# Graph layer of a graph network: four jobs of four head maps a unit in place of two jobs of eight

## The chip, the cores and the metric

The kernel runs on the eight cores of one Trainium2 chip. The batch of 128 graphs is cut into eight equal parts, and each core works on its sixteen graphs alone, with its own copy of the weights. The metric is the device time of the slowest core in microseconds (us).

## The reference, cut to what matters

`x` holds 128 graphs of 128 nodes with 256 features each, and `adj` a mask of 128 by 128 for every graph. Three attention layers come first, and then the graph layer that the change touches. Each layer's result is added to its input and normalised over the features:

```python
for i in range(3):
    x = layernorm(x + attention(x, adj, Wq, Wk, Wv, Wo, bo))      # 4 heads of 64
x = layernorm(x + graph_layer(x, adj, ...))                        # 8 heads of 32

def graph_layer(embs, score_mask, ...):
    m = embs @ map_w.T + map_b
    n = m / norm of each head's 32 features
    cos = n_head @ n_head.T                    # per head, 128 x 128
    cos_adj = (cos, masked, > 0.1)
    q, k = m @ q_w.T + q_b, m @ k_w.T + k_b
    p = softmax(masked(q_head @ k_head.T / sqrt(32))) * keep
    adj = cos_adj * p                          # the gates
    values = embs @ gcn_map_w.T + gcn_map_b
    out = relu((adj @ values_head) @ gcn_W.T / (adj.sum(-1) + 1))
```

All is computed in fp32. The projections split each operand into a high and a low part and add three products.

## The kernel before, in words

A **unit** is a pair of graphs; a core has eight (`UNITS`, numbered 0 to 7). Each engine runs one list of instructions in the order in which its block of the code issues them, and waits on semaphores. There is no scheduler: the order is written out by hand. In the graph layer it stands in one loop per engine, `for step in range(2, UNITS + 3)`, in which four units are at work in turn: `cur = step - 2` has its scores and gates computed, `new = cur + 1` its queries, keys and normalised rows, `ahead = cur + 2` its transposed input and its map and value rows, and `old = cur - 1` its output.

PSUM is two tensors of four banks. `WORK` serves the transposes and projections, `SCORE` the score products alone. A unit's eight heads are two **halves** of four heads. `job(u, half)` issues on TensorE (PE) the products of four heads and both graphs: for each graph and each head `r` the scores `q k` into the first half of bank `r` of `SCORE`, and then the cosines `n n` into the second half of it (line 694 of the profile). Head `r` of a half stands in partitions `32 r` to `32 r + 31` of its operands, so the four heads of a job read four different strips of 32 rows. Each fp32 product is two passes, and so two MATMUL records, in the profile.

For each head `r` of the half, VectorE (DVE) then does `job_maxima` (L1247: mask, and negated maximum, one instruction for each graph), ScalarE (ACT) `graph_exps` (L978: exponentials and row sums, the same), and DVE `job_gates` (L1258: multiply by "cosine above 0.1", and gate sums, the same). PE then transposes the gates (`transpose_gates`, L471 with probs_all) into `WORK` bank 2 and 3, DVE and ACT copy one bank each (`gates_low` L1266, `gates_high` L986), and PE multiplies them with the values (`gated_values` L725). ACT copies the result (`out_copy`), PE transposes it back (`transpose_out` L735), and DVE scales it (`output_rows` L1288).

`job` may not write `SCORE` before all gates of the half before are done: `pe.wait_ge(job_gate, 4 * (2 * u + half))`, where `job_gate` counts heads. It tells DVE that it has ended by `job_psum`, which counts jobs. `output_scale` (three small instructions from L1273 on), `statistics` (L1127, L1132), `map_value_rows` (L1223), `graph_xt_lo` (L1213) and `head_squares` (L1232) are DVE's other work. `transpose_n` (L471 with n_rows) brings the normalised rows to PE's layout and waits for `output_rows` of the unit `old`; ACT copies its result (`graph_n`, L969), and `transpose_gates(cur, 0)` waits for that copy, since both use the same banks. GpSimd (POOL) has its own list: squares, normalised rows, output sums and the end of the layernorm. SyncE only issues transfers.

## Time and profile before

| | |
|---|---|
| median of three runs | 397.36 us (396.97 to 412.63) |
| profiled execution | 396.85 us |
| its span, slowest core | 395.1 us (cores 391.7 to 395.1) |
| busy: PE, DVE, ACT, POOL | 342.8, 273.3, 253.8, 142.8 us |
| graph jobs (L694) | first at 247.1 us, last at 375.6 us |
| mean granted TensorE clock, slowest core | 0.920 |
| share of PE on the chain that ended last | 77% |

The profiled execution lasts 1.75 us longer than its span, for what lies around the span. A busy share is a mean over the whole span; the graph layer is the last third of it. "Idle before" beside an instruction is the time in which its engine had nothing running, and the name behind the arrow is the instruction that released it. The granted clock is 1.0 at 2.4 GHz and 0.5 at 1.2 GHz.

### The profile page before, as it was taken

The page shows a single profiled execution, that of the slowest core. Times are in us where ns is not written, and L with a number is a line of the kernel's source. Part 1 is how long each engine was busy: PE and PEld are TensorE (multiplying, and loading weights), DVE is VectorE, ACT ScalarE, POOL GpSimd, SP SyncE. Part 2 cuts the span into 40 slices and gives each one's busy share as a digit, 9 for nine tenths or more (in the row PEclk, how much of TensorE's full clock was granted, in tenths as well). Part 3 has the DMA queues.
Part 4 walks back from the last instruction along what each step waited for, and adds up shares of the span by engine and source line. Part 5 has one row for each costly group of instructions (what it writes and reads, how often), then busy time and mean ns, then how long its engine had stood idle before and what let it go on. Part 6 is the DMA issues. An engine that isn't in the chain of part 4 may idle for free.

```text
span 395.1 us, 11341 instructions; the slowest of 8 cores (391.7 to 395.1 us)
## 1 busy us (share of the span) xinstructions
PE 342.8 (87%) x4028; PEld 308.4 (78%) x4028; DVE 273.3 (69%) x1312; ACT 253.8 (64%) x941; POOL 142.8 (36%) x211
## 2 busy tenths in 40 slices
PE   6999999999999999999999868788887778885552
PEld 5999999999999999999999756666666666764441
DVE  3467888667788867666757742667777786786664
ACT  1477777777776777677757731557566664766641
POOL 1244655455566544233344340213123132232121
PEclk9999999999999999999999996888989898889555
DMA  7900000130000005000000000000000000000001
GB/s 179 270 21 2 2 2 3 24 100 0 2 2 2 2 16 151 2 2 3 2 2 2 2 2 0 2 2 2 2 2 28 2 30 2 27 19 12 30 27 53
DMA packets 11959, 10.17 MB, mean 26 GB/s; under 512 B 2944, under 2 KB 11904, under 8 KB 11904
## 3 DMA queue, kind: packets, MB, share of 16 engines
q1 hardware_dynamic: 11904, 9.46, 8.4%
q8 instruction: 32, 0.52, 0.5%
q14 instruction: 23, 0.19, 0.2%
HBM read 7.36 MB, written 2.10 MB: 24 GB/s over the span
## 4 chain that ended last, share of the span: by engine, by line
PE 77%; DVE 12%; ACT 6%; issue 3%; DMA 1%; DVEq 0%; SPq 0%; ACTq 0%
PE psum L439 46%; PE psum L471 8%; PE psum L538 6%; PE psum L694 6%; PE psum L515 6%; DVE probs_all L1258 4%; ACT probs_all L978 3%; DVE probs_all L1247 2%; PE psum L735 2%; DMA raw_w<-in_attn_w 1%; DVE probs_t_all L1266 1%; DVE bn L1127 1%; ACT qt L943 1%; PE psum L725 1%; PE psum L555 1%
## 5 line engine op out<-in xcount | busy, mean ns | idle before, releaser
L978 ACT ACTIVATE probs_all<-probs_all,neg_max 128x128 f32<-128x128 f32 x128 | 49.7, 391 | 42.4 <-DVE neg_max L1247 42.4
L864 ACT ACTIVATE probs_all<-probs_all,neg_max 128x128 f32<-128x128 f32 x192 | 74.1, 390 | 1.6 <-DVE neg_max L1087 1.6
L323 POOL TENSOR_TENSOR probs_all<-probs_all,rcp 128x512 f32<-128x512 f32 x24 | 25.0, 1040 | 92.1 <-DVE rcp L1097 92.1
L344 POOL TENSOR_SCALAR x_rows<-y_sum,neg_mean,rstd 128x256 f32<-128x256 f32 x62 | 38.9, 635 | 27.1 <-ACT rstd L890 26.6
L1087 DVE CUSTOM_DVE_ANT_0 probs_all<-psum,attn_mask 128x128 f32<-128x128 f32 x192 | 42.3, 286 | 0.0
L1247 DVE CUSTOM_DVE_ANT_0 probs_all<-psum,graph_mask 128x128 f32<-128x128 f32 x128 | 29.4, 287 | 16.4 <-PE psum L694 16.4
L864 ACT ACTIVATION_READ_ACCUMULATOR probs_all<-probs_all,neg_max 128x1 f32 x192 | 36.3, 189 | 0.0
L1258 DVE SCALAR_TENSOR_TENSOR probs_all<-psum,probs_all 128x128 f32<-128x128 f32 x128 | 31.0, 286 | 6.7 <-ACT probs_all L978 6.1
L881 ACT ACTIVATE ot_hi<-psum 128x512 fp32r<-128x512 f32 x24 | 14.3, 596 | 32.2 <-PE psum L538 32.2
L471 PE MATMUL psum<-ident,probs_all 64*128 64x64 f32 x640 | 29.0, 233 | 4.6 <-DVE probs_all L1258 2.7
L332 POOL TENSOR_TENSOR x_keep<-x_rows,bias_rows 128x512 f32<-128x512 f32 x24 | 31.3, 1303 | 4.7 <-DMA bias_rows<-in_attn_bo 3.2
L1106 DVE COPY probs_t_all<-psum 128x512 f32<-128x512 f32 x24 | 16.6, 691 | 23.0 <-PE psum L471 23.0
L471 PEld LDWEIGHTS psum<-ident,probs_all 64*128 64x128 f32 x640 | 24.4, 145 | 8.8 <-issue 3.8
L694 PE MATMUL psum<-kt,qt 32*128 32x128 f32 x256 | 13.4, 329 | 20.5 <-DVE probs_all L1258 20.5
L439 PE MATMUL psum<-xt_hi,w_hi 128*128 128x256 f32 x128 | 28.0, 301 | 1.8 <-DVE w_lo L1142 1.1
L439 PE MATMUL psum<-xt_hi,g_hi 128*128 128x256 f32 x128 | 29.3, 312 | 0.0
L694 PEld LDWEIGHTS psum<-kt,qt 32*128 32x128 f32 x256 | 10.1, 211 | 23.3 <-issue 13.3
L439 PE MATMUL psum<-xt_lo,g_hi 128*128 128x256 f32 x128 | 27.0, 294 | 0.0
L403 POOL TENSOR_TENSOR y_sum<-scaled,x_rows 128x512 f32<-128x512 f32 x7 | 9.0, 1290 | 49.4 <-DVE scaled L1288 49.4
L439 PE MATMUL psum<-xt_hi,g_lo 128*128 128x256 f32 x128 | 26.9, 293 | 0.0
L515 PE MATMUL psum<-kt,qt 64*128 64x128 f32 x384 | 26.7, 279 | 0.0
L1097 DVE RECIPROCAL rcp<-row_sum 128x4 f32<-128x4 f32 x48 | 8.5, 177 | 25.8 <-ACT probs_all L864 25.8
(120 smaller groups left out, 1015.6 us busy)
## 6 DMA issues: line engine op xcount, KB each, us to landing
x_rows<-in_x SPq DMA_DIRECT2D x8, 256.0 KB, 5.5
raw_w<-in_attn_w SPq DMA_DIRECT2D x2, 1024.0 KB, 9.0
out<-x_rows SPq DMA_DIRECT2D x8, 256.0 KB, 2.1
raw_w<-in_gcn_w SPq DMA_DIRECT2D x1, 1024.0 KB, 7.6
raw_w<-in_attn_w SPq DMA_DIRECT2D x2, 256.0 KB, 5.8
raw_w<-in_attn_w SPq DMA_DIRECT2D x1, 512.0 KB, 6.9
bias_rows<-in_attn_bo SPq DMA_DIRECT2D x3, 128.0 KB, 3.9
mask_words<-in_adj SPq DMA_DIRECT2D x8, 32.0 KB, 5.6
```

The costliest lines, as they stand in the source:

```text
L323: pool.tensor_tensor(probs[s][:, 0], probs[s][:, 0], rcp[s][:, 0:H].unsqueeze(2).to_broadcast([P, H, N]), ALU.mult).then_inc(probs_ready[0 ...
L332: pool.tensor_tensor(x_keep[s][:].rearrange("p (b f) -> p b f", b=GB), x_rows[:, it % NT, s], bias_rows[:].unsqueeze(1).to_broadcast([P, G ...
L344: last = pool.tensor_scalar(x_rows[:, it % NT, s, b], y_sum[s][:, b * D:(b + 1) * D], neg_mean[s][:, b:b + 1], rstd[s][:, b:b + 1], ALU.ad ...
L439: last = pe.matmul(dst, left[a](c), right[b](c), start=(k == 0), stop=(k == n - 1))
L471: return pe.transpose(psum[s][:, bank + a, o * HP:(o + 1) * HP], rows[half], ident[half, half])
L515: last = pe.matmul(psum[s][:, SC0 + r, o:o + N], qt[s][rows, c, b * N:(b + 1) * N], kt[s][rows, c, b * N:(b + 1) * N], start=True, stop=True)
L694: last = pe.matmul(SCORE[:, r, o + b * N:o + (b + 1) * N], left[s][rows, half, nodes], right[s][rows, half, nodes], start=True, stop=True)
L864: last = act.activation(probs[s][:, b, h, :], probs[s][:, b, h, :], ACT.Exp, scale=-1.0, bias=neg_max[s][:, b * H + h:b * H + h + 1], accu ...
L978: last = act.activation(job_probs[half][:, b, r], job_probs[half][:, b, r], ACT.Exp, scale=-1.0, bias=neg_max[half][:, b * 4 + r:b * 4 + r ...
L1087: last = dve.tensor_tensor_reduce(probs[s][:, r, h, :], psum[s][:, SC0 + r, h * N:(h + 1) * N], attn_mask[:, it % NT, s, h % GB], 1.0, FAR ...
L1247: last = dve.tensor_tensor_reduce(job_probs[half][:, b, r], SCORE[:, r, b * N:(b + 1) * N], graph_mask[:, t, s, b], 1.0, FAR, ALU.add, ALU ...
L1258: last = dve.scalar_tensor_tensor(job_probs[half][:, b, r], SCORE[:, r, o:o + N], THRESHOLD, job_probs[half][:, b, r], ALU.is_gt, ALU.mult ...
```

## The change

Each half's job is cut in two: `job(u, half, p)` computes the heads `2p` and `2p + 1` alone, in two of the four banks of `SCORE`. It waits only for the gates of the same two banks in the half before (`4 * (2 * u + half) - 2 + 2 * p`). `job_psum` now counts four jobs a unit, and DVE waits for it ahead of every second head. The lists of PE, DVE and ACT are written in a new order, in which a unit's first two jobs are issued during the unit before it. The number of products, of maxima, exponentials and gates stays as it was. POOL's list is not touched. The hunk of ScalarE's list is left out of the diff; in it each pair of `graph_exps` stands together, `gates_high(cur, 0)` moves to the end of the step, and `inverse_norms` and `out_copy` stand between the pairs.

```diff
--- before.py
+++ after.py
@@ -675,21 +675,21 @@
                             last = transpose_half(0, 2, c * GB + b, n_rows[s][:, b, c * P:(c + 1) * P], a)
                 last.then_inc(g_n_psum, 1)
 
-            def job(u, half):
+            def job(u, half, p):
 
                 s = u % 2
-                if half == 0:
+                if (half, p) == (0, 0):
                     pe.wait_ge(g_q_ready, u + 1)
                     pe.wait_ge(g_k_ready, u + 1)
                     pe.wait_ge(g_n_ready, u + 1)
                 if (u, half) == (0, 0):
                     pe.wait_ge(y_ready[1], LAST + FULL)
                 else:
-                    pe.wait_ge(job_gate, 4 * (2 * u + half))
+                    pe.wait_ge(job_gate, 4 * (2 * u + half) - 2 + 2 * p)
                 for left, right, o in ((qt, kt, 0), (m_rows, m_rows, GB * N)):
                     for b in range(GB):
                         nodes = slice(b * N, (b + 1) * N)
-                        for r in range(4):
+                        for r in (2 * p, 2 * p + 1):
                             rows = slice(r * DK, (r + 1) * DK)
                             last = pe.matmul(SCORE[:, r, o + b * N:o + (b + 1) * N], left[s][rows, half, nodes],
                                              right[s][rows, half, nodes], start=True, stop=True)
@@ -778,35 +778,40 @@
 
 
             graph_transpose_x(1)
+            job(0, 0, 0)
             graph_map_value(1, 0)
             graph_map_value(1, 1)
+            job(0, 0, 1)
 
             for step in range(2, UNITS + 3):
                 ahead, new, cur, old = step, step - 1, step - 2, step - 3
-                if cur < UNITS:
-                    job(cur, 0)
                 if old >= 0:
                     transpose_gates(old, 1)
                 if new < UNITS:
                     graph_project_q(new)
+                if cur < UNITS:
+                    job(cur, 1, 0)
                 if old >= 0:
                     gated_values(old)
                 if new < UNITS:
                     graph_project_k(new)
-                if ahead < UNITS:
-                    graph_transpose_x(ahead)
                 if cur < UNITS:
-                    job(cur, 1)
+                    job(cur, 1, 1)
                 if old >= 0:
                     transpose_out(old)
                 if ahead < UNITS:
-                    graph_map_value(ahead, 0)
+                    graph_transpose_x(ahead)
                 if new < UNITS:
                     transpose_n(new)
-                if ahead < UNITS:
-                    graph_map_value(ahead, 1)
                 if cur < UNITS:
                     transpose_gates(cur, 0)
+                if new < UNITS:
+                    job(new, 0, 0)
+                if ahead < UNITS:
+                    graph_map_value(ahead, 0)
+                    graph_map_value(ahead, 1)
+                if new < UNITS:
+                    job(new, 0, 1)
 
 
         @block.scalar
@@ -937,7 +942,7 @@
                 if u < 2:
                     act.wait_ge(scores_psum[s], LAST + FULL)
                 else:
-                    act.wait_ge(job_psum, 2 * u - 2)
+                    act.wait_ge(job_psum, 4 * u - 4)
                 act.wait_ge(g_q_psum, u + 1)
                 for c in range(DC):
                     last = act.activation(qt[s][:, c, :], WORK[:, 0, c * GB * N:(c + 1) * GB * N], ACT.Identity,
@@ -1020,40 +1025,37 @@
...
@@ -1235,10 +1237,11 @@
             def job_maxima(u, half, r):
 
                 t, s = unit(u)
+                if r % 2 == 0:
+                    dve.wait_ge(job_psum, 4 * u + 2 * half + r // 2 + 1)
                 if r == 0:
                     if (u, half) == (0, 0):
                         dve.wait_ge(graph_mask_ready, NT * STREAMS)
-                    dve.wait_ge(job_psum, 2 * u + half + 1)
                     if u > 0:
                         dve.wait_ge(gates_psum, 2 * (u - 1) + half + 1)
                     else:
@@ -1353,52 +1356,54 @@
 
 
             graph_xt_lo(1)
+            job_maxima(0, 0, 0)
+            job_maxima(0, 0, 1)
             map_value_rows(1, 0)
 
             for step in range(2, UNITS + 3):
                 ahead, new, cur, old, older = step, step - 1, step - 2, step - 3, step - 4
-                if new < UNITS:
-                    map_value_rows(new, 1)
-                if cur < UNITS:
-                    job_maxima(cur, 0, 0)
-                    job_maxima(cur, 0, 1)
-                if old >= 0:
-                    gates_low(old, 1)
-                if new < UNITS:
-                    head_squares(new)
                 if cur < UNITS:
                     job_maxima(cur, 0, 2)
                     job_maxima(cur, 0, 3)
+                if new < UNITS:
+                    map_value_rows(new, 1)
+                if old >= 0:
+                    gates_low(old, 1)
+                if cur < UNITS:
                     job_gates(cur, 0, 0)
                     job_gates(cur, 0, 1)
+                    job_maxima(cur, 1, 0)
+                    job_maxima(cur, 1, 1)
+                if new < UNITS:
+                    head_squares(new)
                 if old >= 0:
                     output_scale(old)
                 if cur < UNITS:
                     job_gates(cur, 0, 2)
+                    job_gates(cur, 0, 3)
+                    job_maxima(cur, 1, 2)
+                    job_maxima(cur, 1, 3)
+                if old >= 0:
+                    output_rows(old)
+                if ahead < UNITS:
+                    graph_xt_lo(ahead)
+                if cur < UNITS:
+                    job_gates(cur, 1, 0)
+                    job_gates(cur, 1, 1)
+                if new < UNITS:
+                    job_maxima(new, 0, 0)
+                    job_maxima(new, 0, 1)
+                if cur < UNITS:
+                    gates_low(cur, 0)
                 if step == 2:
                     statistics(LAST, 1)
                 if older >= 0:
                     statistics(ATTN_ITS + older // STREAMS, older % STREAMS)
                 if cur < UNITS:
-                    job_gates(cur, 0, 3)
-                if ahead < UNITS:
-                    graph_xt_lo(ahead)
-                if cur < UNITS:
-                    job_maxima(cur, 1, 0)
-                    job_maxima(cur, 1, 1)
-                if old >= 0:
-                    output_rows(old)
-                if cur < UNITS:
-                    job_maxima(cur, 1, 2)
-                    job_maxima(cur, 1, 3)
-                    job_gates(cur, 1, 0)
+                    job_gates(cur, 1, 2)
+                    job_gates(cur, 1, 3)
                 if ahead < UNITS:
                     map_value_rows(ahead, 0)
-                if cur < UNITS:
-                    job_gates(cur, 1, 1)
-                    gates_low(cur, 0)
-                    job_gates(cur, 1, 2)
-                    job_gates(cur, 1, 3)
             finish_rows(UNITS - 1)
```

On **TensorE**, in the steady loop, around the transposes of a unit's first gates (the last L471 row) and the next unit's first job. Before:

```order
L471 MATMUL psum<-ident,n_rows 128x64 x8
L439 MATMUL psum<-g_hi,xt_hi 128x512 x2
L439 MATMUL psum<-g_lo,xt_hi 128x512 x2
L439 MATMUL psum<-g_hi,xt_lo 128x512 x2
L471 MATMUL psum<-ident,probs_all 128x64 x16
L694 MATMUL psum<-kt,qt 128x128 x8
L694 MATMUL psum<-m_rows 128x128 x8
```

And now:

```order
L471 MATMUL psum<-ident,n_rows 128x64 x8
L471 MATMUL psum<-ident,probs_all 128x64 x16
L694 MATMUL psum<-kt,qt 128x128 x4
L694 MATMUL psum<-m_rows 128x128 x4
L439 MATMUL psum<-g_hi,xt_hi 128x512 x2
L439 MATMUL psum<-g_lo,xt_hi 128x512 x2
L439 MATMUL psum<-g_hi,xt_lo 128x512 x2
```

The map products (L439) stood ahead of the gate transposes and stand behind them now, and the job of sixteen products has become one of eight; its second part follows the map products.

On **VectorE**, in the steady loop, around a job's last maxima (the rows of the kind ISA; each has a second record, which writes the maximum, and four pairs are a pair of heads). Before:

```order
L1258 SCALAR_TENSOR_TENSOR probs_all,gate_sum<-psum,probs_all 128x128 x2
L1127 BN_STATS bn<-y_sum 128x6 x2
L1132 BN_AGGR mean_var<-bn 128x2 x2
L1258 SCALAR_TENSOR_TENSOR probs_all,gate_sum<-psum,probs_all 128x128 x2
L1213 TENSOR_TENSOR xt_lo<-psum,xt_hi 128x2x4x64
L1247 ISA probs_all,neg_max<-psum,graph_mask 128x128
```

And now, where the first gates of a unit's second half are made:

```order
L1291 SCALAR_TENSOR_TENSOR scaled<-psum,total 128x512
L1215 TENSOR_TENSOR xt_lo<-psum,xt_hi 128x2x4x64
L1261 SCALAR_TENSOR_TENSOR probs_all,gate_sum<-psum,probs_all 128x128 x4
L1250 ISA probs_all,neg_max<-psum,graph_mask 128x128
L1250 ISA neg_max 128x1
```

The gates of a pair of banks are now followed at once by the maxima of the next half in the same banks, with nothing between them; before, another operation stood between. This is so at three of a unit's four jobs; at the fourth one copy of map rows (L1225) stands between.

## Rows read from the trace of the kernel before

**Rows 1.** Windows: stretch, length, busy us of PE, PEld, DVE, ACT, POOL; clock; DMA.

```profile
0.00:240.00 240.00, 231.80 (x2608) 218.34 (x2608) 167.10 (x684) 164.16 (x586) 106.21 (x152) 0.99 0.12 33
...
299.20:316.60 17.40, 13.84 (x184) 11.35 (x185) 13.37 (x79) 11.24 (x45) 5.04 (x8) 0.90 0.05 17
309.00:310.00 1.00, 1.00 (x9) 1.00 (x6) 0.88 (x8) 0.33 (x2) 0.00 (x0) 0.50 0.00 0
```

**Rows 2.** Timeline of TensorE: start us, length us, instruction, count [idle before <-releaser].

```profile
299.22 0.73 PE L694 MATMUL psum<-kt,qt 32*128 32x128 f32 x16 [1.72 <-DVE probs_all L1258]
299.74 0.66 PE L694 MATMUL psum<-m_rows 32*128 32x128 f32 x16
300.32 0.71 PE L471 MATMUL psum<-ident,probs_all 64*128 64x64 f32 x16
300.96 0.51 PE L439 MATMUL psum<-xt_hi,g_hi 128*128 128x256 f32 x2
...
302.58 1.08 PE L725 MATMUL psum<-probs_t_all,map_value 128*32 128x128 f32 x32
303.60 0.50 PE L439 MATMUL psum<-xt_hi,g_hi 128*128 128x256 f32 x2
...
306.35 0.46 PE L471 MATMUL psum<-ident,x_rows 64*128 64x64 f32 x8 [1.07 <-ACT kt L952]
307.57 0.73 PE L694 MATMUL psum<-kt,qt 32*128 32x128 f32 x16 [0.76 <-DVE probs_all L1258]
...
312.60 0.73 PE L439 MATMUL psum<-g_hi,xt_hi 128*128 128x512 f32 x2
...
314.18 0.72 PE L471 MATMUL psum<-ident,probs_all 64*128 64x64 f32 x16
...
351.26 0.73 PE L694 MATMUL psum<-kt,qt 32*128 32x128 f32 x16 [1.72 <-DVE probs_all L1258]
...
367.60 1.24 PE L694 MATMUL psum<-kt,qt 32*128 32x128 f32 x16 [1.72 <-DVE probs_all L1258]
```

**Rows 3.** Timeline of VectorE, one unit and the last; the same columns.

```profile
297.54 0.69 DVE L1266 COPY probs_t_all<-psum 128x512 f32<-128x512 f32 x1 [1.54 <-PE psum L471]
...
298.99 0.69 DVE L1223 TENSOR_TENSOR map_value<-psum,row_bias 128x512 f32<-128x512 f32 x1
300.45 0.29 DVE L1247 CUSTOM_DVE_ANT_0 probs_all<-psum,graph_mask 128x128 f32<-128x128 f32 x1 [0.78 <-PE psum L694]
...
301.30 0.69 DVE L1266 COPY probs_t_all<-psum 128x512 f32<-128x512 f32 x1
301.90 0.68 DVE L1232 TENSOR_REDUCE head_sq<-square 128x16 f32<-128x512 f32 x1
...
304.46 0.43 DVE L1273 TENSOR_TENSOR total<-gate_sum,row_sum 128x16 f32<-128x16 f32 x1
...
305.95 0.75 DVE L1127 BATCH_NORM_STATS2 bn<-y_sum 128x6 f32<-128x256 f32 x2
...
307.01 0.29 DVE L1258 SCALAR_TENSOR_TENSOR probs_all<-psum,probs_all 128x128 f32<-128x128 f32 x1
...
369.75 0.29 DVE L1247 CUSTOM_DVE_ANT_0 probs_all<-psum,graph_mask 128x128 f32<-128x128 f32 x1 [2.29 <-PE psum L694]
...
373.07 0.17 DVE L1273 TENSOR_TENSOR total<-gate_sum,row_sum 128x16 f32<-128x16 f32 x1
...
382.41 0.29 DVE L1258 SCALAR_TENSOR_TENSOR probs_all<-psum,probs_all 128x128 f32<-128x128 f32 x1
```

**Rows 4.** Timeline of TensorE in an attention layer: a score group and its successor.

```profile
100.23 1.11 PE L515 MATMUL psum<-kt,qt 64*128 64x128 f32 x16
101.27 1.10 PE L538 MATMUL psum<-probs_t_all,v_rows 128*64 128x128 f32 x16
```

**Rows 5.** Timeline of ScalarE: the copy of the transposed normalised rows.

```profile
312.71 0.60 ACT L969 ACTIVATE m_rows<-psum 128x512 f32<-128x512 f32 x1 [1.40 <-PE psum L471]
```

**Rows 6.** Timeline of TensorE ahead of the first graph job.

```profile
242.55 0.70 PE L439 MATMUL psum<-g_hi,xt_hi 128*128 128x512 f32 x2 [1.50 <-DVE xt_lo L1213]
```

More of the change, by code:

```diff
@@ L1022, in _ @@
                 ahead, new, cur, old, oldest = step, step - 1, step - 2, step - 3, step - 5
+                if cur < UNITS:
+                    graph_exps(cur, 0, 0)
+                    graph_exps(cur, 0, 1)
+                if 0 <= old < UNITS:
+                    gates_high(old, 1)
+                if step == 3:
+                    rstd_of(LAST, 1)
                 if 0 <= oldest < UNITS - 1:
                     rstd_of(ATTN_ITS + oldest // STREAMS, oldest % STREAMS)
-                if 0 <= old < UNITS:
-                    gates_high(old, 0)
-                if step == 3:
-                    rstd_of(LAST, 1)
-                if cur < UNITS:
-                    graph_exps(cur, 0, 0)
-                if 0 <= old < UNITS:
-                    gates_high(old, 1)
-                if new < UNITS:
-                    inverse_norms(new)
-                if cur < UNITS:
-                    graph_exps(cur, 0, 1)
                 if new < UNITS:
@@ L1040, in _ @@
                     graph_exps(cur, 0, 2)
+                    graph_exps(cur, 0, 3)
+                if new < UNITS:
+                    inverse_norms(new)
+                if 0 <= old < UNITS:
+                    out_copy(old)
                 if new < UNITS:
@@ L1043, in _ @@
                 if cur < UNITS:
-                    graph_exps(cur, 0, 3)
+                    graph_exps(cur, 1, 0)
+                    graph_exps(cur, 1, 1)
                 if ahead < UNITS:
                     graph_xt_hi(ahead)
-                if 0 <= old < UNITS:
-                    out_copy(old)
-                if cur < UNITS:
-                    graph_exps(cur, 1, 0)
-                    graph_exps(cur, 1, 1)
                 if new < UNITS:
@@ L1056, in _ @@
                     graph_exps(cur, 1, 3)
+                    gates_high(cur, 0)
             rstd_of(ATTN_ITS + (UNITS - 1) // STREAMS, (UNITS - 1) % STREAMS)
@@ L1359, in _ @@
                 ahead, new, cur, old, older = step, step - 1, step - 2, step - 3, step - 4
-                if new < UNITS:
-                    map_value_rows(new, 1)
-                if cur < UNITS:
-                    job_maxima(cur, 0, 0)
-                    job_maxima(cur, 0, 1)
-                if old >= 0:
-                    gates_low(old, 1)
-                if new < UNITS:
-                    head_squares(new)
                 if cur < UNITS:
@@ L1377, in _ @@
                     job_gates(cur, 0, 2)
+                    job_gates(cur, 0, 3)
[8 more added lines that the diff above has]
+                    job_gates(cur, 1, 1)
+                if new < UNITS:
+                    job_maxima(new, 0, 0)
+                    job_maxima(new, 0, 1)
+                if cur < UNITS:
+                    gates_low(cur, 0)
                 if step == 2:
@@ L1382, in _ @@
                 if cur < UNITS:
-                    job_gates(cur, 0, 3)
-                if ahead < UNITS:
-                    graph_xt_lo(ahead)
-                if cur < UNITS:
-                    job_maxima(cur, 1, 0)
-                    job_maxima(cur, 1, 1)
-                if old >= 0:
-                    output_rows(old)
-                if cur < UNITS:
-                    job_maxima(cur, 1, 2)
-                    job_maxima(cur, 1, 3)
-                    job_gates(cur, 1, 0)
+                    job_gates(cur, 1, 2)
+                    job_gates(cur, 1, 3)
                 if ahead < UNITS:
                     map_value_rows(ahead, 0)
-                if cur < UNITS:
-                    job_gates(cur, 1, 1)
-                    gates_low(cur, 0)
-                    job_gates(cur, 1, 2)
-                    job_gates(cur, 1, 3)
             finish_rows(UNITS - 1)
```

## The prediction

> **What bounds the kernel now.** I read the windows first. In the attention layers TensorE (PE) is busy 231.80 of 240 us, at a granted clock of 0.99; in a unit of the graph layer it is busy 13.84 of 17.40 us and VectorE (DVE) 13.37, ScalarE 11.24, at a clock of 0.90 [rows 1]. No engine bounds this part: waits between engines do, and only they are touched. From the timeline of PE, the first job of unit 3 starts at 299.22, that of unit 6 at 351.26: 17.35 us a unit [rows 2]. The waits then have to be found one by one. On DVE, the copy of gates waits 1.54 us for PE's transposes, which stand behind slow map products, and the maxima wait 0.78 us for a job [rows 3]. On PE, the job waits 1.72 and 0.76 us for the last gates, and the input transposes 1.07 us for the keys [rows 2]. So gates, job and maxima are in series: nothing else can fill `SCORE` meanwhile.
>
> The price of that loop: DVE's last gate of a half gives way to the next operation at 298.99, the job starts at 299.22, the first maximum at 300.45 [rows 2, 3]. That is 0.23 us to the job, and 1.23 us from its start. Behind the last gate of the other half PE starts sooner, so I take 0.15 and 1.2: **1.35 us from gates to maxima**.
>
> **Does half a job take half the time?** This decides the sign. The whole job is 32 records (two passes of 16 products), from 299.22 to 300.32: 1.10 us, 0.034 each. They go in turn to four strips of 32 rows. In the attention layers a score group goes to two strips (of 64 rows): 16 records from 100.23 to 101.27, 1.04 us, 0.065 each, twice as much, with the same 128 columns [rows 2, 4]. So a strip takes about 0.13 us for each pass and the strips work side by side. A new job has 16 records on only two strips: at 0.065 each it takes 1.04 us, as long as the whole job now. Its latency stays at 1.2 us, and there are four a unit in place of two. The other bound is 0.034 each, 0.54 us, if the instruction count sets the time. I take 1.04, since the score group is the same form but for the height of the strips.
>
> **The new unit, step by step.** Pieces, all at full clock. On DVE: four maxima or four gates 0.85 (300.45 to 301.30), a copy or a wide operation 0.60 (301.30 to 301.90), statistics 1.06 (305.95 to 307.01) [rows 3]. On PE: gate transposes 0.64, a projection 1.62, gated values 1.02, a map product 1.58 (the last two map products' half, 312.60 to 314.18) [rows 2]. DVE's own work is 13.37 now [rows 1]; `total` took 0.43 us beside POOL and takes 0.17 without [rows 3], and in the new order POOL is not at work there, so 13.1 to 13.4.
>
> Let zero be the end of the maxima of the first pair, half 1, unit `c`.
> - Head squares 0.6, output scale 0.6, gates 0.85: DVE at 2.05. Job (1,1) needs them: 2.2 to 3.25 on PE, which has ended the key projection at 1.6. Maxima 3.4 to 4.25. **DVE waits 1.35.**
> - Output rows to 4.85, input low part to 5.5, gates to 6.35. `transpose_n` waits for these output rows: 5.0 to 5.4; ScalarE's copy takes 0.60 [rows 5], to 6.1; gate transposes 6.1 to 6.75. Only then job (0,0) of the next unit, 6.75 to 7.8: 0.17 later than its gates allow. Maxima 7.95 to 8.8. **Waits 1.6.**
> - Gate copy, statistics, gates: to 11.3. PE has done both map products by 11.0. Job (0,1) 11.5 to 12.5, while DVE copies map rows (0.60). Maxima 12.7 to 13.55. **Waits 0.8.**
> - Map rows, gate copy, gates: to 15.6. PE has done gate transposes and query projection (12.5 + 0.64 + 1.62 = 14.8). Job (1,0), maxima from 17.0 to **17.85**. **Waits 1.35.**
>
> The exponentials (two heads, four instructions) have over 5 us between their maxima and their gates each time, so ScalarE, busy 11.24 us a unit, hides. The waits are 5.1 us; now they are 17.40 - 13.37 = 4.0. What goes is the 1.54 behind the map products, which no longer stand ahead of the gate transposes; what comes is two more trips through PE. A unit costs 17.85 - 17.35 = +0.5 us; six intervals lie between the first jobs of units 1 and 7: **+3.2**, with 0.2 for rounding. (With 0.54 us jobs each trip is 0.5 shorter, 2.0 a unit.)
>
> **Start.** PE stands still 1.50 us ahead of unit 1's map products [rows 6]. The new job (0,0,0) lies in that hole, and unit 0's second half is no longer behind its first. By the same steps the first jobs of unit 1 end 1.2 to 2.7 us sooner, the latter if the filled hole keeps PE at full clock there. **-2.5.**
>
> **End.** In the last unit the job starts at 367.60 at half clock, and the first maximum comes 2.15 us later; its last gate is at 382.41 [rows 2, 3]. There is no other unit to cover: four jobs in series in place of two, with some of their wait filled by the previous unit's output. Between 0 and 2 x 2.15; I take **+1.0**, near the low end, since the first of the four is issued ahead.
>
> **Clock.** Now the clock is at half for about a fifth of each unit (mean 0.90) [rows 1], each time behind the stretch in which PE waits 1.07 and 0.76 us with only eight transposes between [rows 2]. That fall costs the present unit its 1.54 us wait. In the new unit the worst stretch is 0.9 plus 0.7 us of idle around `transpose_n` (4.1 to 6.1): a little less idle than the 1.83 that is followed by a fall each time, and like the single 1.72, which mostly is not. The map products follow there, 3.2 us at full clock against 0.3 us of room, so half clock costs 1.1 us or more. Bounds 0 and 7 x 2.1 = 15; I take three of seven units, **+3.3**.
>
> Sum: 396.85 + 3.2 - 2.5 + 1.0 + 3.3 = 401.85. The profiled execution stands 0.5 us below the median shown, so **402 us**, 1.2% above. A measurement of this kernel can tell about 2%.
>
> One more row: behind a job of strips the first two records of a projection last 0.51 us, while twelve take 1.62 from 300.96 to 302.58, 0.27 for two [rows 2]. So the step from strips to the whole array costs up to 0.24 us. The Trainium skill (TensorEngine Tiling (Array Packing), Key Properties) says that a change of tiling mode drains the array. By that rule each of the two added jobs of a unit costs two such steps, 1 us a unit at the row's bound and 7 in all if nothing covered them. Most lie in PE's idle of 3.7 us a unit, so the sum leaves them out and the range holds them.
>
> **Rivals.**
> - **The clock falls in every unit** (0.27). The idle around `transpose_n` is followed by a half clock each time: job (0,0) takes 1.04 us more and the first map products 1.1 us more than their room. 1.1 to 2.1 us in each of seven units above 398.6 (the sum without the clock's term): 406 to 413, **408**. It decides "slower" from 0.96 us a unit on. For: the present 1.83 us does so. Against: the new hole is smaller and PE is busier, 14.1 us of 17.85. The Trainium skill (TensorE: Matmul & The Clock Gate, A second HAM failure mode) tells of a kernel whose short idles between product groups made the clock swing; this trace's 0.90 agrees.
> - **Instruction count sets a job's time** (0.13). Then each of about 32 jobs is 0.5 us shorter: -2.0 x 7 units - 2 at the ends = -16: **386**. For: fewer instructions. Against: the score group's 0.065 [rows 4].
> - **The new waits are covered** (0.03): ScalarE or PE makes other holes wider and the pairs run through; about 394.
>
> My forecast has 0.57 and a range of its own of 396 to 405. The range for 8 in 10 reaches to both rivals: 386 to 412. Below 389.4 (over 2% faster): 0.14. Within 2%: 0.57. Above 405.3: 0.29.
>
> **What would show it.** L694 records in a new job start 0.065 us apart, and first maxima come 1.2 us behind a job's start (count rival: 0.035, 0.7). DVE waits for L694 four times a unit, near 5 us in sum, and for the gate transposes hardly at all. `transpose_n` waits for the output rows. The distance of units is 17.6 to 18.1 us. Fewer than eight falls of the clock. I am wrong if the wait for the keys or for exponentials ends on DVE's path, or if PE, not DVE, sets the unit.

## The result: slower by 4.9%

The changed kernel takes 416.76 us (four runs, 416.02 to 417.59) against 397.36 us: a ratio of 1.0487, 95% interval 1.0458 to 1.0517. The forecast was 402 us, the range 386 to 412. In some executions several cores show a lower granted clock from the start and take longer: times here are medians of the executions without it, and where every execution had it (the kernel without cosines, below) only the cores without it are read. The slowest core's span went from 395.1 to 415.8 us, by 20.7 us. That core starts its graph layer 1.35 us later than the slowest core of before did (its transposes of unit 1 start at 241.9 and not at 240.6); a fall of the clock at 196 us, in the attention layers, which two of the eight cores had, goes with it.

First the windows of the changed kernel, one unit of the slowest core and one microsecond within it (stretch, length, busy us of PE, PEld, DVE, ACT, POOL, clock, DMA):

```profile
299.00:319.30 20.30, 17.53 (x186) 14.48 (x188) 12.79 (x78) 11.49 (x46) 5.03 (x8) 0.84 0.04 14
301.00:302.00 1.00, 1.00 (x3) 0.81 (x4) 1.00 (x9) 0.53 (x3) 0.00 (x0) 0.50 0.00 0
```

A unit lasts 20.36 us (mean of five; 285.26 to 305.63 below is one) and not 17.35, at a mean granted clock of 0.84 where it was 0.90 [rows 1]. PE is busier (17.5 us and not 13.8), DVE has 12.8 us of work (13.4 before) and is idle for 7.5 us. What DVE waits for is in the groups of instructions; of the page of before, and then of after:

```profile
L1247 DVE CUSTOM_DVE_ANT_0 probs_all<-psum,graph_mask 128x128 f32<-128x128 f32 x128 | 29.4, 287 | 16.4 <-PE psum L694 16.4
```
```profile
L1250 DVE CUSTOM_DVE_ANT_0 probs_all<-psum,graph_mask 128x128 f32<-128x128 f32 x128 | 29.6, 287 | 57.8 <-PE psum L694 57.8
L1261 DVE SCALAR_TENSOR_TENSOR probs_all<-psum,probs_all 128x128 f32<-128x128 f32 x128 | 29.1, 284 | 0.0
```

The maxima waited 16.4 us for jobs and now wait 57.8. The timeline of PE in one steady unit of the changed kernel (start, length, instruction, count, idle before):

```profile
285.26 0.71 PE L694 MATMUL psum<-kt,qt 32*128 32x128 f32 x8
285.81 0.61 PE L694 MATMUL psum<-m_rows 32*128 32x128 f32 x8
286.36 0.71 PE L471 MATMUL psum<-ident,probs_all 64*128 64x64 f32 x16
...
289.50 0.71 PE L694 MATMUL psum<-kt,qt 32*128 32x128 f32 x8 [0.81 <-DVE probs_all L1261]
...
293.72 0.71 PE L694 MATMUL psum<-kt,qt 32*128 32x128 f32 x8 [0.42 <-DVE probs_all L1261]
...
296.61 0.46 PE L471 MATMUL psum<-ident,n_rows 64*128 64x64 f32 x8 [0.75 <-DVE scaled L1291]
297.85 1.03 PE L471 MATMUL psum<-ident,probs_all 64*128 64x64 f32 x16 [0.78 <-ACT m_rows L974]
298.80 1.22 PE L694 MATMUL psum<-kt,qt 32*128 32x128 f32 x8
299.81 1.06 PE L694 MATMUL psum<-m_rows 32*128 32x128 f32 x8
...
305.63 0.71 PE L694 MATMUL psum<-kt,qt 32*128 32x128 f32 x8
```

And of DVE, where it waits longest:

```profile
293.37 0.29 DVE L1261 SCALAR_TENSOR_TENSOR probs_all<-psum,probs_all 128x128 f32<-128x128 f32 x1
...
294.92 0.29 DVE L1250 CUSTOM_DVE_ANT_0 probs_all<-psum,graph_mask 128x128 f32<-128x128 f32 x1 [1.26 <-PE psum L694]
...
300.92 0.29 DVE L1250 CUSTOM_DVE_ANT_0 probs_all<-psum,graph_mask 128x128 f32<-128x128 f32 x1 [2.87 <-PE psum L694]
...
306.84 0.29 DVE L1250 CUSTOM_DVE_ANT_0 probs_all<-psum,graph_mask 128x128 f32<-128x128 f32 x1 [1.95 <-PE psum L694]
```

Three things are to be seen. A job of 16 records takes 1.10 us (285.26 to 286.36), as long as one of 32 did [rows 2]. The idle places are those foretold: 0.75 us ahead of `transpose_n`, for the output rows, and 0.78 us ahead of the gate transposes, for ScalarE's copy. Then the clock falls to half: the same job takes 2.0 us from 298.80 on, and the map products behind it take 4.8 us, to 305.63, where 3.2 was expected. The fall lasts about 6.8 us where it lasted 3.4 before. It comes in every unit on seven of the eight cores; core 0 went without it in one.

### The profile page after: what moved, and what is told of

Its sections match the earlier page's. It is cut to its first block, busy times and chain, and to the rows that moved or that the text cites. A ratio compares the mean times of both kernels' runs of the same rounds, so it can differ in the third digit from the quotient of the medians.

```text
span 415.8 us, 11341 instructions; the slowest of 8 cores (410.3 to 415.8 us)
## 1 busy us (share of the span) xinstructions
PE 368.0 (89%) x4028; PEld 330.7 (80%) x4028; DVE 270.7 (65%) x1312; ACT 255.2 (61%) x941; POOL 143.6 (35%) x211
## 4 chain that ended last, share of the span: by engine, by line
PE 75%; DVE 16%; ACT 3%; issue 2%; DMA 2%; SPq 0%; DVEq 0%; ACTq 0%
PE psum L439 42%; PE psum L694 10%; PE psum L471 8%; PE psum L538 6%; PE psum L515 5%; DVE probs_all L1250 4%; DVE probs_all L1261 3%; DMA raw_w<-in_attn_w 2%; DVE probs_t_all L1269 1%; DVE scaled L1291 1%; DVE map_value L1225 1%; DVE head_sq L1234 1%; ACT m_rows L974 1%; PE psum L555 1%; DVE bn L1129 1%
## 5 line engine op out<-in xcount | busy, mean ns | idle before, releaser
L1250 DVE CUSTOM_DVE_ANT_0 probs_all<-psum,graph_mask 128x128 f32<-128x128 f32 x128 | 29.6, 287 | 57.8 <-PE psum L694 57.8
L694 PE MATMUL psum<-kt,qt 32*128 32x128 f32 x256 | 27.9, 345 | 15.0 <-DVE probs_all L1261 14.9
L471 PE MATMUL psum<-ident,probs_all 64*128 64x64 f32 x640 | 30.2, 239 | 10.5 <-ACT m_rows L974 5.9
L694 PEld LDWEIGHTS psum<-kt,qt 32*128 32x128 f32 x256 | 20.8, 226 | 22.2 <-DVE probs_all L1261 18.6
L471 PEld LDWEIGHTS psum<-ident,probs_all 64*128 64x128 f32 x640 | 25.6, 150 | 13.1 <-DVE probs_all L1261 8.1
L380 POOL TENSOR_TENSOR square<-map_value 128x512 f32<-128x512 f32 x8 | 8.3, 1039 | 78.2 <-DVE map_value L1225 78.2
L991 ACT ACTIVATE probs_t_all<-psum 128x512 f32<-128x512 f32 x16 | 9.4, 589 | 34.8 <-PE psum L471 34.8
L1261 DVE SCALAR_TENSOR_TENSOR probs_all<-psum,probs_all 128x128 f32<-128x128 f32 x128 | 29.1, 284 | 0.0
L439 PE MATMUL psum<-xt_hi,w_hi 128*128 128x256 f32 x128 | 28.1, 302 | 0.8 <-DVE xt_lo L1077 0.6
L439 PE MATMUL psum<-xt_hi,g_hi 128*128 128x256 f32 x128 | 28.2, 302 | 0.0
L538 PE MATMUL psum<-probs_t_all,v_rows 128*64 128x128 f32 x384 | 26.3, 279 | 0.0
L439 PE MATMUL psum<-xt_lo,w_hi 128*128 128x256 f32 x128 | 26.2, 287 | 0.0
```

The costliest lines, as they stand in the source:

```text
L439: last = pe.matmul(dst, left[a](c), right[b](c), start=(k == 0), stop=(k == n - 1))
L471: return pe.transpose(psum[s][:, bank + a, o * HP:(o + 1) * HP], rows[half], ident[half, half])
L538: last = pe.matmul(psum[s][r * DH:(r + 1) * DH, WK0, o:o + N], v_rows[s][:, v:v + DH], probs_t[s][:, r, c * GB + b, :], start=True, stop=True)
L694: last = pe.matmul(SCORE[:, r, o + b * N:o + (b + 1) * N], left[s][rows, half, nodes], right[s][rows, half, nodes], start=True, stop=True)
L1250: last = dve.tensor_tensor_reduce(job_probs[half][:, b, r], SCORE[:, r, b * N:(b + 1) * N], graph_mask[:, t, s, b], 1.0, FAR, ALU.add, ALU ...
L1261: last = dve.scalar_tensor_tensor(job_probs[half][:, b, r], SCORE[:, r, o:o + N], THRESHOLD, job_probs[half][:, b, r], ALU.is_gt, ALU.mult ...
```

## Experiments

The "idle products" below multiply the identity by itself, two records each in the timeline, some 0.27 us at full clock, into a PSUM bank that nobody reads at the time; nothing uses their result. Three theories are named in the expectations: **IDLE** (the clock falls behind idle stretches of PE, and that is the larger part of the loss), **STRIPS** (a job on two strips takes as long as one on four), and **WEAK** (work on few strips itself keeps the clock low).

### Two strips at a time, in the kernel before

```diff
-                for left, right, o in (...):
-                    for b in range(GB):
-                        for r in range(4):
+                for pair in range(2):
+                  for left, right, o in (...):
+                    for b in range(GB):
+                        for r in (2 * pair, 2 * pair + 1):
```

> The kernel before, with the 16 products of each job issued in another order: first those of the heads 0 and 1 (score and cosine, both graphs), then those of the heads 2 and 3. Same products, same waits, same lists on every engine; only two strips of 32 rows are in turn at a time in place of four. Theory STRIPS (a job's time is set by how many strips take turns): its 32 records start 0.065 us apart in place of 0.034, a job takes 2.1 us in place of 1.1, the first maximum comes 2.2 us behind the job's start in place of 1.23, so each of 16 jobs puts 1.0 us on the path: about 397 + 14 = 411 us. Rival COUNT (the number of records sets it): 0.034 apart, 397 us. A second question: theory IDLE (the clock falls behind idle stretches of TensorE) expects one fall of about 3.4 us a unit as before, mean clock of a unit near 0.90; theory WEAK (products on two strips themselves keep the clock low) expects the fall to be twice as long, as in the changed kernel, mean clock near 0.83.

Measured: 415.14 us, ratio 1.0436 (1.0388 to 1.0484). PE's timeline of one job:

```profile
288.04 0.71 PE L695 MATMUL psum<-kt,qt 32*128 32x128 f32 x8 [1.71 <-DVE probs_all L1259]
...
288.60 0.38 PE L695 MATMUL psum<-kt,qt 32*128 32x128 f32 x2
...
289.15 0.61 PE L695 MATMUL psum<-m_rows 32*128 32x128 f32 x8
289.69 0.52 PE L471 MATMUL psum<-ident,probs_all 64*128 64x64 f32 x10
```

The first eight records take 0.52 us, 0.065 each, and the job 1.65 us (288.04 to 289.69) where it took 1.10. COUNT is out: the same 32 records in another order cost 17 us. The size was not as written: 1.65 and not 2.1 us, since records of the second pair of strips already ran beside those of the first: the row at 288.60 shows two of them, 0.56 us behind the job's start. So 0.55 us a job is the strips' own cost, 9 us for 16 jobs, and the rest, some 8 us, came with more falls of the clock (mean 0.86 from 285 to 350 us; no run parts the two). It does not separate WEAK from IDLE: here there were one or two falls a unit.

### The hole ahead of `transpose_n` filled

```diff
                 if ahead < UNITS:
                     graph_transpose_x(ahead)
+                    for _ in range(3):
+                        pe.matmul(WORK[:, 2, 0:P], ident[:], ident[:], start=True, stop=True)
                 if new < UNITS:
                     transpose_n(new)
```

> The changed kernel, with three idle products (identity by identity, 128 columns, into a bank of WORK that nobody reads then) between the transposes of the input and those of the normalised rows, where TensorE waits 0.75 us for output_rows. They are 0.75 us of extra work in a hole. Theory IDLE: the fall of the clock behind this stretch (0.75 and 0.78 us of idle with 8 transposes between) goes or gets rare, the map products take 3.2 us in place of 4.8, and the unit falls from 20.36 us towards 17.9: 416.8 - 7 x 2.4 = 400 us; if only some units lose it, in between. Theory WEAK or STRIPS alone: the hole was no cause, 416 to 420 us, clock as it was.

Measured: 403.35 us, ratio 1.0153 (1.0104 to 1.0202): 13.4 us less than the changed kernel, by 18 products of extra work. The windows of one unit (columns as above), and then PE's timeline around the filled hole:

```profile
293.30:311.20 17.90, 15.38 (x194) 12.83 (x191) 12.79 (x78) 11.54 (x46) 5.03 (x8) 1.00 0.05 17
```
```profile
290.55 0.94 PE L619 MATMUL psum<-ident 128*128 128x128 f32 x6
291.42 0.46 PE L471 MATMUL psum<-ident,n_rows 64*128 64x64 f32 x8
292.66 0.71 PE L471 MATMUL psum<-ident,probs_all 64*128 64x64 f32 x16 [0.78 <-ACT m_rows L980]
293.30 0.71 PE L699 MATMUL psum<-kt,qt 32*128 32x128 f32 x8
...
297.93 0.71 PE L699 MATMUL psum<-kt,qt 32*128 32x128 f32 x8 [0.50 <-DVE probs_all L1267]
...
311.20 0.71 PE L699 MATMUL psum<-kt,qt 32*128 32x128 f32 x8
```

The clock is 1.00 through the unit, and from unit 1 to the last unit in all eight cores. The second hole (0.78 us) is still there and by itself does no harm. The unit is 17.90 us (293.30 to 311.20); the forecast's schedule gave 17.85.

### The control: the same products where PE is busy

The three products stand behind the map products, ahead of job (new,0,1), behind a wait for the two copies of gates out of the bank that they write.

> The changed kernel with the same three idle products in another place: behind the map products, where TensorE is busy, ahead of the job (new,0,1). A control for the run that filled the hole ahead of transpose_n. Theory IDLE: the falls stay, and 0.75 to 1.5 us of work come onto TensorE's path in each unit: 421 to 427 us. Rival (any more work raises the clock): 400 to 412 us with a clock above 0.93.

Measured: 420.81 us, ratio 1.0595 (1.0548 to 1.0642). PE's timeline on the slowest core, and then three of the cores (span, clock):

```profile
298.54 1.22 PE L699 MATMUL psum<-kt,qt 32*128 32x128 f32 x8
299.56 1.06 PE L699 MATMUL psum<-m_rows 32*128 32x128 f32 x8
...
304.58 0.83 PE L619 MATMUL psum<-ident 128*128 128x128 f32 x6
305.34 0.71 PE L699 MATMUL psum<-kt,qt 32*128 32x128 f32 x8
```
```profile
core 3: 418.2 us, clock 0.896
core 4: 418.5 us, clock 0.895
core 5: 405.2 us, clock 0.935
```

The idle products are the six records at 304.58. On cores 3 and 4, which set the time, the falls stay (job at 298.54: 2.0 us at half clock). On the six others some went: core 5 has units of 17.96 us without a fall and of 19.5 us with one of 3.4 us, and its span is shorter than any core's in the profiled execution of the changed kernel (410.3 us at least). So the control is mixed. In the hole the three products took the fall from every unit but the last, on every core; elsewhere they took some of them on some cores, and the kernel became 4 us slower. The place counts for more than the amount of work, but the amount is not nothing, and why it helped some cores is open.

### One product in place of three

> The changed kernel with one idle product (0.27 us) ahead of transpose_n in place of three (0.8 us). Theory IDLE: the hole is 0.5 us in place of 0 or 0.75; some units keep the fall and some lose it: 405 to 413 us, between 404.4 and 416.8. Rival (a fixed cost of the change that three products removed by accident of timing): no order between one and three.

Measured: 412.0 to 415.2 us in three executions, between 403.35 and 416.76. Its cores differ with the number of units in which the clock fell (core, span, clock):

```profile
core 0: 410.2 us, clock 0.913
...
core 3: 400.6 us, clock 0.935
```

### The second hole filled with real work

`graph_map_value(ahead, 0)` is moved to between `transpose_n` and `transpose_gates`.

> The changed kernel, with the first map products of the unit ahead moved from behind job (new,0,0) to between the transposes of the normalised rows and the gate transposes: the second hole (0.78 us, waiting for ScalarE's copy) is filled with 1.58 us of work that has to be done anyway. Gate transposes and job come up to 1.0 us later. Theory IDLE: with one hole of 0.75 us left the clock holds, the unit is about 18.8 us: 416.8 - 7 x 1.5 = 406 us. Theory WEAK: the two stretches at half clock stay, and the job comes later still: 417 to 424 us.

Measured: 420.36 us, ratio 1.0561 (1.0519 to 1.0603). The expectation of 406 missed. PE's timeline from one pair of strips to the next:

```profile
299.77 0.71 PE L694 MATMUL psum<-kt,qt 32*128 32x128 f32 x8
...
304.39 0.71 PE L694 MATMUL psum<-kt,qt 32*128 32x128 f32 x8 [1.87 <-DVE probs_all L1262]
304.94 1.01 PE L694 MATMUL psum<-m_rows 32*128 32x128 f32 x8
```

The gate transposes and the job at 299.77 run at full clock, as foretold. But the map products had also covered the time until job (new,0,1) may go: with one of two left there, PE idles 1.87 us ahead of 304.39, and the clock falls there (the job's second half takes 1.01 in place of 0.61 us; in the next units the fall comes 1 to 3 us later). The hole was moved and made larger.

### One map product ahead of the job

> The changed kernel with the first map products of the unit ahead moved from behind job (new,0,0) to ahead of it, behind the gate transposes. Both holes ahead of the gate transposes stay, so the clock falls as before; but the fall then meets the map products, which use the whole array, in place of a job on two strips. Theory WEAK (gate transposes and a job on two strips at half clock are what keeps it there for a second stretch): one stretch a unit in place of two, mean clock near 0.9, and, as the job comes 1.6 to 2.5 us later and delays its maxima, 412 to 420 us. Rival (the length has another cause): two stretches, 0.83, and 420 to 426 us.

Measured: 423.47 us, ratio 1.0659 (1.0605 to 1.0713). The mean clock from 290 to 350 us was 0.89, and some units had one fall of 3.4 us, as WEAK expects; but the unit got longer, and other falls lasted 6.8 us and more (on core 1 17.1 us in unit 1 and 10.2 us in unit 2). The time is the rival's. Why the fall in the changed kernel lasts twice as long as before stays open.

### The kernel before, two of its holes filled, and then all three

```diff
+                    fill(3, 4)                        # ahead of graph_transpose_x
                     graph_transpose_x(ahead)
+                    fill(3, 3)                        # ahead of job(cur, 1)
...
                     transpose_gates(cur, 0)
+                    pe.wait_ge(g_mv_ready, 2 * ahead + 1)
+                    fill(0, 6)                        # second version alone
```

`fill(bank, n)` issues `n` idle products into a bank of `WORK`; the conditions on `ahead` are left out here.

> The kernel before, with four idle products between the key projection and the transposes of the input (idle 1.07 us) and three between these and the second job (idle 0.76 us). Theory IDLE: the fall that follows this stretch in each unit (3.4 us, mean clock 0.90) goes; the map products that DVE's copy of gates waits for (1.54 us) end earlier: 0.7 to 1.5 us less in each of six or seven units, 387 to 393 us. If the fall is bound to something else: 397 to 400 us with the clock at 0.90.

Measured: 394.44 us, ratio 0.9917 (0.9885 to 0.9948). Short of the expectation, for a reason that PE's timeline shows:

```profile
296.74 0.80 PE L699 MATMUL psum<-kt,qt 32*128 32x128 f32 x16 [1.72 <-DVE probs_all L1267]
297.26 1.14 PE L699 MATMUL psum<-m_rows 32*128 32x128 f32 x16
```

The fall was pushed to the hole that was left, the 1.72 us ahead of the first job: while the two other holes were open, the clock had mostly held there.

> The kernel before, with idle products in all three places where TensorE stands still in a unit: four and three around the input transposes (as in the run before) and six behind the transposes of a unit's first gates (idle 1.72 us), into bank 0 of WORK. In the run with the first two places filled, cores that had no fall of the clock had a unit of 15.9 us, and with one fall 17.35. Theory IDLE: no fall in the steady part, 15.9 us a unit: 397.4 - 7 x 1.45 = 387 us. Rival: the idle products themselves delay the job, or the clock falls anyway: 392 to 400 us.

Measured: 386.69 us (385.5 to 387.5), ratio 0.9734 (0.9694 to 0.9773). The windows of one unit, and then PE's timeline at its two ends:

```profile
294.80:310.70 15.90, 15.54 (x210) 13.15 (x211) 13.18 (x79) 11.26 (x45) 5.05 (x8) 1.00 0.05 18
```
```profile
293.03 1.60 PE L619 MATMUL psum<-ident 128*128 128x128 f32 x12
294.81 0.73 PE L699 MATMUL psum<-kt,qt 32*128 32x128 f32 x16 [0.18 <-DVE probs_all L1270]
...
310.72 0.50 PE L699 MATMUL psum<-kt,qt 32*128 32x128 f32 x8 [0.19 <-DVE probs_all L1270]
```

No fall until 348 us on any core (the last two units have fewer holes filled), and a unit of 15.91 us (294.81 to 310.72), with the gaps that remain below 0.2 us. This is the number that the forecast lacked: at full clock the kernel before needs 15.9 us a unit and the changed one 17.9. The profile of before has one such unit, on core 1: its first jobs start at 262.82 and 278.67 us, 15.85 apart (unit 1), without a fall between them.

### The waits of the last two units filled too, in both kernels

> As the run before this one, and idle products (2 to 7 at each of ten places) in the waits of the last two units too, where the clock is at half for the last 30 us. Theory IDLE: the clock holds until the last gates; jobs, gate transposes and gated values of the last units take half their time, 4 to 6 us less than without: 381 to 383 us. If the waits of the end are too long to fill so: no more than 1 us less, or, with idle products at half clock in the way, 1 to 3 us more.

Measured: 382.97 us, ratio 0.9642 (0.9589 to 0.9694). This beats both kernels.

> The changed kernel with the three idle products ahead of transpose_n and idle products (2 to 10 at each of nine places) in the waits of the last two units. Theory IDLE: the clock holds to the last gates; the kernel before gained about 4 us from the same at its end (from 386.5 to 383.0), with two jobs of 1.1 us there; here four jobs of 1.04 us are in series, so 4 to 7 us: 397 to 400 us, against 404.4 without. What is left against the kernel before with all its holes filled (383) is then the price of the change at full clock: 2.0 us in each of seven units, 14 us, and 1 to 3 at the end. If it were only the clock that made the change slow, it would come down to 383 to 387.

Measured: 397.54 us, ratio 1.0010 (0.9977 to 1.0043). In both kernels the clock now holds almost throughout; of this run and of the one before it:

```profile
core 7: 396.7 us, clock 0.981
core 7: 382.9 us, clock 0.976
```
```profile
367.10 0.71 PE L699 MATMUL psum<-kt,qt 32*128 32x128 f32 x8
359.30 0.73 PE L699 MATMUL psum<-kt,qt 32*128 32x128 f32 x16 [0.18 <-DVE probs_all L1291]
```

With the same care for the clock on both sides the change costs 397.5 - 383.0 = 14.6 us. On the slowest cores the last unit's first job starts 106.8 and 94.4 us behind that of unit 1 (it starts at 367.10 and 359.30), so 12.4 us of it stand in these six units and the rest at the two ends. Falls cost the changed kernel 416.8 - 397.5 = 19.2 us and the kernel before 397.4 - 383.0 = 14.4 us. So of the 19.4 us that the change lost, 14.6 are lost at full clock too, and 4.8 are the falls that it has more of.

### The changed kernel with jobs of half the length

```diff
-                for left, right, o in ((qt, kt, 0), (m_rows, m_rows, GB * N)):
+                for left, right, o in ((qt, kt, 0), (m_rows, m_rows, GB * N))[0:2 if u == 0 else 1]:
```

> The changed kernel with the three idle products ahead of transpose_n, and without the cosine products of all units but the first (the gates then read the first unit's cosines; that part of the computation is left out). A job is then 8 records on two strips, 0.52 us, which is the time that 16 records on four strips would take; waits and lists stay. The unit without falls was 17.90 us. Theory STRIPS: the trip from gates to maxima falls from 1.35 to 0.85 us, four a unit, one of them partly covered: 16.0 us a unit, 404 - 7 x 1.9 - 1 at the end = 390 us. Rival ORDER (the new order of the lists sets the unit, not the length of the jobs): 402 to 404 us. If the shorter jobs open holes and the clock falls again: 395 to 400, with a clock below 0.95.

The kernel leaves out the cosine products of all units but the first, so that a job has half its records, on the same two strips. The four cores read, 4 to 7, took 383.6 to 385.6 us, against 396.9 to 400.6 with full jobs. Their median, and then the timeline of PE on core 4 at the first job of three units following each other:

```profile
die 1 (median of its cores): 384.4 us, clock 0.952
```
```profile
270.57 0.71 PE L699 MATMUL psum<-kt,qt 32*128 32x128 f32 x8
...
286.12 0.71 PE L699 MATMUL psum<-kt,qt 32*128 32x128 f32 x8
...
302.23 0.71 PE L699 MATMUL psum<-kt,qt 32*128 32x128 f32 x8
```

The unit from 286.12 to 302.23 is 16.11 us, as STRIPS expects (16.0), and so are those behind it; the one ahead of it is shorter, since it has no statistics to compute yet. By these cores the kernel would take about 387 us, against 390 expected. So 1.8 us of a unit's 17.9 are the doubled length of the jobs. And even without that cost the new order does not get below the old one at full clock (15.9): by this run, cutting the job in two would have brought nothing even if half a job took half the time. A half job spread over all four strips was not tried: a pair of heads lies on two strips, and other splits would have TensorE write a bank while DVE reads it.

## Why the prediction was wrong, point by point

- **A job on two strips takes 1.04 us.** Right: 1.10 us to the next instruction, 0.065 per record [rows 4]; its rival COUNT (0.13) is out by the first experiment.
- **The trip from gates to maxima costs 1.35 us.** Right: from 293.58, the end of the last gate's slot (0.21 us behind its start at 293.37), to 294.92 it is 1.34.
- **The schedule of a unit.** Right at full clock: 17.90 against 17.85. By legs: job (1,0) to (1,1) 4.22 us (4.25 written), (1,1) to next (0,0) 4.82 in the filled kernel (4.55; `transpose_n` starts 0.13 us later than written and the copy behind it takes 0.14 us more), (0,0) to (0,1) 4.63 (4.75), (0,1) to (1,0) 4.23 (4.3). That the sum agrees to 0.05 us is in part luck, as one leg too long and three too short cancel.
- **The clock: +3.3 us, three falls in seven units.** This is the step that failed. On the slowest core it fell in all seven, and in the steady units each fall cost 20.36 - 17.90 = 2.46 us: from job (0,0) to (0,1) 6.83 us in place of 4.63, the rest in the gate transposes. The filled kernel gives 416.8 - 403.4 = 13.4 us back; the fall of the last unit stays in it. The argument set 1.6 us of idle in two pieces against two cases of before, 1.83 in two pieces (always a fall on the core read, though not in core 1's unit of 15.85 us) and 1.72 in one (mostly none), and took the middle. The case of two pieces with only short transposes between was the nearer one. And the 1.72 us were no proof of safety: with the two other holes filled, the fall came there. The price per fall was too low as well: 1.1 us or more was written, and the fall, 6.8 us long where before's was 3.4, cost 2.46.
- **The rival "the clock falls in every unit"** (0.27) is what happened; its price, 1.1 to 2.1 us a unit, was below the 2.46 measured, and the range was cut at 412, below the rival's own upper end of 413.
- **The start: -2.5 us.** Measured -0.9: from the transposes of unit 1 (241.93 us) to its job (1,0,1) (264.91) 23.0 us, against 23.85 before to the job that starts at 264.43. The fall of unit 1 lies in this stretch (6.61 us from job (0,0) to (0,1) and not 4.63); without it the start would be about as written.
- **The end: +1.0 us.** Mis-sized. From the job at 385.50 us (PE idles 3.46 us ahead of it) to the end it is 30.3 us, against 27.5 from [rows 2]'s 367.60: +2.8, with the jobs in series at half clock. The stretch ahead of it, from job (6,0,1) at 366.73 on, took 18.8 us against 16.3. Filling the waits of the last two units took 5.8 us from this kernel and 3.7 from the one before.
- **The comparison as a whole.** A unit at full clock was set against one of before that contained its own fall (17.35). The 0.5 us is right as such a difference. At full clock on both sides the loss is 2.0 us a unit; the fall, which cost the kernel before 1.45 us a unit, hid three quarters of it.

The row of the end, from PE's timeline of the changed kernel's last unit (its idle time before, in brackets, is that of the point on the end):

```profile
385.50 1.22 PE L694 MATMUL psum<-kt,qt 32*128 32x128 f32 x8 [3.46 <-DVE probs_all L1261]
```

Together the 20.7 us of the span are 1.35 (the core starts its graph layer later), -0.9 (start), five steady units of 3.0, 2.4 from there to 385.50 and 2.8 behind it.

The Trainium skill (TensorE: Matmul & The Clock Gate, A second HAM failure mode) tells of short idles between groups of products that make the clock swing. This case's traces agree: the mean clock of a unit was 0.84 in the changed kernel and 1.00 with one of its two idle pieces filled.

The Trainium skill (TensorEngine Tiling (Array Packing), Key Properties) says that a change of tiling mode drains the array. In the trace of the changed kernel a step from strips to the whole array costs about 0.1 us: the second pair of records of a projection starts 0.34 us behind the first (251.60 to 251.94 behind a job, 287.00 to 287.34 behind gate transposes), and later pairs follow 0.24 us apart. Whether that is the drain is not shown. The prediction bounded a step at 0.24 us and left it out of the sum; a unit that agrees to 0.05 us by legs that cancel cannot tell a cost of this size.

## What to carry to other kernels

Before a job is cut into parts that fill fewer strips of the array, divide its time by the strips that take turns, not by its instructions: here half a job took all of its time. Where the granted clock is below 1 in a stretch, work out the kernel before at full clock too, since a change is judged against that and not against a unit with a fall in it. And fill PE's short holes with idle products before reordering anything: they gave the kernel before 3.6% here; a hole left over, or a new one, takes the fall over.

## What the runs showed of the hardware that was not expected

- Two idle pieces of 0.75 and 0.78 us with eight transposes between were followed by half clock in every unit of seven cores; with the first filled, the second alone was not, in any unit but the last of any core.
- Idle products 0.8 us long per unit made the changed kernel 13.4 us faster; thirteen products per unit, 3.5 us of work, made the kernel before 11 us faster. The same 0.8 us where PE is busy made the changed kernel 4 us slower, though six of eight cores lost some of their falls.
- A fall lasted 6.8 us when a job on two strips and map products followed it, and 3.4 us in the steady units of the kernel before. The cause is open: the run meant to settle it had falls of both lengths.
- Records of two other strips start beside those of the first two, before the last of these have started: 32 records issued pair of strips by pair of strips took 1.65 us, not 2.1.
